# A recurrence with a feed-forward network in its gaps: VectorE's pieces in another order

**Trace summary.** How to read it: one execution, slowest core, us unless ns; L and a number is a source line. 1 busy time by engine, 2 the same in 40 slices (tenths; PEclk the granted TensorE clock), 3 DMA queues, 4 the chain that set the end, 5 groups by cost and what they waited for, 6 DMA issues and landing times.

```text
span 1532.2 us, 104479 instructions
## 1 busy us (share of the span) xinstructions
PE 1454.9 (95%) x40972; PEld 1311.8 (86%) x40972; DVE 1274.7 (83%) x7840; ACT 1226.6 (80%) x8832; POOL 463.3 (30%) x1541
## 2 busy tenths in 40 slices
PE   1299999999999999999999999999999999999997
PEld 0299889998989989899989988998898989899886
DVE  6888888888888888888888888888888888888874
ACT  4788888888888888888888888888888888888862
POOL 0033333333333333333333333333333333333320
PEclk9999999999999999999999999999999999999999
DMA  9200000000000000000000000000000000000001
GB/s 361 117 4 4 4 5 4 5 5 18 5 19 4 5 18 5 18 5 18 4 5 19 4 18 4 19 5 18 5 4 19 5 18 5 19 4 5 18 4 36
DMA packets 9633, 33.07 MB, mean 22 GB/s; under 512 B 945, under 2 KB 1201, under 8 KB 7986
## 3 DMA queue, kind: packets, MB, share of 16 engines
q1 hardware_dynamic: 9138, 26.40, 4.7%
HBM read 22.20 MB, written 4.19 MB: 17 GB/s over the span
## 4 chain that ended last, share of the span: by engine, by line
PE 82%; DVE 10%; ACT 3%; DMA 3%; issue 2%; DVEq 0%; SPq 0%; ACTq 0%
PE rec L510 49%; PE ps_gate L581 11%; PE ps_up L581 10%; PE ps_y L598 10%; DVE r L801 3%; PE ps_had L547 2%; DMA wd_buf<-in_w_gate 2%; ACT t_parts L401 2%; DVE t_parts L731 2%; DVE rec L782 1%; DVE rec L762 1%; DVE wd_buf L810 1%; ACT t_full L404 1%; DVE wu_lo L700 1%; DVE wg_lo L700 1%
## 5 line engine op out<-in xcount | busy, mean ns | idle before, releaser
L510 PEld LDWEIGHTS rec<-t_parts,c_lo 128*128 128x128 f16 x16384 | 499.7, 96 | 155.1 <-ACT t_parts L401 99.8
L401 ACT ACTIVATE t_parts<-r 128x16 f16<-128x16 f32 x2048 | 425.0, 208 | 247.5 <-DVE r L801 213.7
L510 PE MATMUL rec<-t_parts,c_lo 128*128 128x32 f16 x16384 | 582.9, 177 | 24.8 <-ACT t_parts L401 22.5
L510 PE MATMUL rec<-t_parts,c_hi 128*128 128x32 f16 x16384 | 581.4, 177 | 1.9 <-DVE t_parts L731 0.8
L510 PEld LDWEIGHTS rec<-t_parts,c_hi 128*128 128x128 f16 x16384 | 496.4, 96 | 3.9 <-DVE t_parts L731 3.7
L731 DVE TENSOR_TENSOR t_parts<-t_full,t_parts 128x16 f16<-128x16 f32 x2048 | 359.2, 175 | 149.0 <-ACT t_full L404 147.3
L801 DVE TENSOR_REDUCE r<-rec 128x16 f32<-128x64 f32 x2048 | 430.1, 223 | 52.3 <-PE rec L510 13.2
L404 ACT ACTIVATE t_full<-r 128x16 f32<-128x16 f32 x2048 | 408.4, 199 | 0.0
L933 POOL TENSOR_TENSOR p_terms<-p_terms,track 128x96 f32<-128x96 f32 x256 | 98.9, 386 | 337.3 <-ACT p_terms L416 337.3
L598 PE MATMUL ps_y<-wd_buf,hid_hi 128*128 128x512 f16 x512 | 193.7, 379 | 0.2 <-ACT hid_hi L441 0.2
L939 POOL TENSOR_TENSOR r_rest<-p_terms,r_terms 128x96 f32<-128x96 f32 x256 | 99.1, 387 | 230.6 <-ACT r_terms L420 219.3
(11 more groups left out here) (114 smaller groups left out, 2312.5 us busy)
## 6 DMA issues: line engine op xcount, KB each, us to landing
raw<-in_w_down SPq DMA_DIRECT2D x2, 2048.0 KB, 12.8
track<-in_w_up SPq DMA_DIRECT2D x1, 4096.0 KB, 18.7
wd_buf<-in_w_gate SPq DMA_DIRECT2D x1, 4096.0 KB, 27.7
x_res<-in_x_rows SPq DMA_DIRECT2D x16, 256.0 KB, 3.5
out_rows<-y_sb SPq DMA_DIRECT2D x16, 256.0 KB, 2.2
track<-in_x_state SPq DMA_DIRECT2D x1, 3840.0 KB, 13.9
wd_buf<-in_coupling SPq DMA_DIRECT2D x1, 1024.0 KB, 5.5
track<-in_x_state SPq DMA_DIRECT2D x1, 256.0 KB, 2.7
```

What stands on the lines that cost most here:

```text
L401: act.activation(t_parts[:, i % 2, 2 * x:2 * x + 2, 0, :], half(r[:, i, :], x).rearrange("p (k b) -> p k b", b=B), ACT.Tanh, scale=AQ[i] / ...
L510: done = pe.matmul(wide[h][:, 0:copies, 0:moving, o:o + B], w[:, kt, a * P:(a + 1) * P], src.broadcast_to((P, copies, moving, B)), start=( ...
```

**Starting point.**

| what | before |
|---|---|
| time, median of 3 runs | 1534.39 us (1533.75 to 1534.99) |
| time of the profiled execution | 1533.99 us |
| its span | 1532.2 us |
| TensorE matmul busy | 1454.9 us (95%) |
| VectorE busy | 1274.7 us (83%), 7840 instructions |
| ScalarE busy | 1226.6 us (80%) |
| granted TensorE clock | 0.997 |
| reduces (L801) between 300 and 1300 us, two a stage | 1447, that is 1.382 us a stage |
| VectorE's waits for `t_full` in that stretch | 103.6 us, 538 times |
| stage interval, most stages | 1.36 us |
| the same, 8 stages a chunk with four rotation matmuls each | 1.42 us |
| the same, stage 0 with a first-part `rotated_low` of 128 columns (reduce 858.38 to 859.83) | 1.45 us |
| the same, stage 0 with the first output piece of a chunk (TensorE 804.00 to 805.47) | 1.47 us |

**Computes.**

```python
# scan over T = 256 steps, state q, p of 8 x 512; four derivatives a step (Runge-Kutta)
dq = q - q ** 3 / 3.0 - p + drive + tanh(q) @ coupling.T + bias
dp = EPSILON * (q + ALPHA - BETA * p)
q, p = clip(q + DT/6 * (dq1 + 2*dq2 + 2*dq3 + dq4)), clip(p + DT/6 * (...))
# over all 2048 rows of the trace of q (512 wide, INTER = 2048)
x = fwht(q_trace * SU_ug) / SCALE
x_up   = x @ W_up.T   * (Wscale_ug[:INTER] * SCALE)
x_gate = x @ W_gate.T * (Wscale_ug[INTER:] * SCALE)
h = fwht(silu(x_gate) * x_up * SU_dp) / SCALE
out = x_in + h @ W_down.T * (Wscale_dp * SCALE)
```

**Change tried.**

`base` goes behind the second `t_low` and no longer waits for the second half of `r`, which ScalarE's tanh, waited for by `t_low`, implies. `hidden` (stage 1) and `hidden_low` (stage 3) go from behind the stage's pieces to in front of them. The first part's two `rotated_low` pieces go from stage 0 to the front of stage 2 of the same steps. The second part's one piece of 256 columns becomes two of 128, at the end of stage 3 of step 18 and of stage 0 of step 19. Output is made in 8 pieces of 64 columns instead of 16 of 32: `output_scaled` at the end of stage 0, `output` in front of stage 2 of the same step. The semaphore counts follow.

```diff
-Y_PARTS = 16
+Y_PARTS = 8
...
-                        pe.wait_ge(xlo_ready, 3 * c + 2 * part)
+                        pe.wait_ge(xlo_ready, 4 * c + 2 * part)
...
-                        pe.wait_ge(xlo_ready, 3 * (c + 1))
+                        pe.wait_ge(xlo_ready, 4 * (c + 1))
...
                 def base():
-                    if i:
-                        dve.wait_ge(r_ready[i][1], now)
...
                 t_low(i, 0, now)
+                t_low(i, 1, now)
                 base()
-                t_low(i, 1, now)
                 cubic()
...
-            def ffn(n, s, recur):
+            def ffn_early(n, s, recur):
+                g = unit(n, HID_LAG)
+                if g is not None and s == 1:
+                    hidden(g, recur)
+                if g is not None and s == 3:
+                    hidden_low(g, recur)
+                if s == 2:
+                    for part in range(Y_PARTS):
+                        c = in_chunk(n, Y_FROM + part)
+                        if c is not None and c < CHUNKS - 1:
+                            output(c, part)
+                    for x in range(2):
+                        c = in_chunk(n, XHI_AT[0] + 1 + x)
+                        if c is not None:
+                            rotated_low(c, 0, 2 * x, 2)
+
+            def ffn_late(n, s):
                 if 2 <= n <= IT + 1:
                     down_low(n - 2, s)
                 if s == 0:
                     if 2 <= n < 6:
                         hidden_scales(n - 2)
-                    for x in range(2):
-                        c = in_chunk(n, XHI_AT[0] + 1 + x)
-                        if c is not None:
-                            rotated_low(c, 0, 2 * x, 2)
-                    c = in_chunk(n, XHI_AT[1] + 1)
-                    if c is not None:
-                        rotated_low(c, 1, 0, KT)
-                    for part in range(Y_PARTS + 1):
-                        c = in_chunk(n, Y_FROM + part)
-                        if c is None or c == CHUNKS - 1:
-                            continue
-                        if part:
-                            output(c, part - 1)
                     for part in range(Y_PARTS):
                         c = in_chunk(n, Y_FROM + part)
                         if c is not None and c < CHUNKS - 1:
...
-                g = unit(n, HID_LAG)
-                if g is not None and s == 1:
-                    hidden(g, recur)
-                if g is not None and s == 3:
-                    hidden_low(g, recur)
+                for x, (after, slot) in enumerate(((0, 3), (1, 0))):
+                    c = in_chunk(n, XHI_AT[1] + after)
+                    if c is not None and s == slot:
+                        rotated_low(c, 1, 2 * x, 2)

             def body(n, recur):
...
                 for s in range(STAGES):
+                    ffn_early(n, s, recur)
                     if recur:
                         stage(s, now, now * 2 * SW, now * SW, n == 0 and s == 0)
-                    ffn(n, s, recur)
+                    ffn_late(n, s)
                     if recur:
                         next_r(s, now)
```

**Outcome.** Run time went down by 0.58%.

| what | before | after |
|---|---|---|
| median | 1534.36 us (1533.75 to 1534.99, 4 runs) | 1525.50 us (1525.38 to 1525.63, 4 runs) |
| ratio after / before | | 0.9942 (95% interval 0.9930 to 0.9954) |
| span of the profiled execution | 1532.2 us | 1523.8 us |
| recurrence: first reduce of the first stage to first reduce of the last | 1415.20 us | 1409.68 us |
| from that last reduce to the end | 48.64 us | 45.68 us |

The change gained 8.9 us (0.58%). In the profiled executions 5.5 us of it lie in the recurrence and 3.0 us behind it.

What follows compares the result with a forecast made beforehand. The prediction took the loop of reduce, tanh and thirty-two matmuls, not VectorE, to bound ordinary stages. Its terms: 1534.4 - 1.9 (net of chunk places) - 0.8 (late base) - 2.4 (end) = 1529.3 us, range 1525.5 to 1533.5.

Steps and rivals of the forecast that it cites:

- An ordinary stage gains nothing: Most of the 1024 recurrence stages: reduces stay 1.36 us apart, so moving hidden pieces and base gives nothing there.
- Places in stage 0: Stage 0 savings: whole rotated low part 3.3 us, first-part rotation pieces 2.9 us, waiting first output piece 1.4 us.
- halved it fits: Stage 0 with the whole 256-column rotated low part, interval 1.59 us: halving it saves about 0.22 x 15 = 3.3 us.
- The half moved to stage 3 waits for `xh_hi`: Stage 3 of the step before: waiting for ScalarE's xh_hi pushes the reduce about 0.38 us, 15 times, 5.7 us back.
- A late base is worth 0.8 us: Base behind the second low part: no longer holds that part when VectorE's issue hiccups, 0.8 us saved.
- The end: 2.4 us: Kernel's end: eight pieces remove the 1.33 us x_res wait and shorten both sets, saving about 2.4 us.
- The risk: Stages 1 and 3: hidden piece delays first low part, stalling matmuls 0.02 us each; 10 us, 1539.5 us; slower 0.10.

**Why the prediction was right in direction and short in size.**

I forecast 1529.3 us, 5.1 us faster; it came to 1525.5 us, 8.9 us faster, at the low edge of my range of 1525.5 to 1533.5.

**The main cause.** The gain comes from making the output in eight pieces a chunk and not sixteen. That constant alone, in the kernel before, gave a ratio of 0.9931; with the add also taken to the front of stage 2 it gave 0.9933, 10.2 us less, against 0.9942 for the whole change. Sixteen pieces filled stage 0 of all 16 steps. There they met the rotated pieces in three stages of a chunk, and in a fourth the first scaled piece waited for the add right before it (0.09 to 0.23 us each). They also ran on to the end, where VectorE waited 1.33 us for `x_res`, loaded only when the previous chunk was out. Eight pieces fill eight steps in a row and end before any of these places.

The rest of the change nearly cancels. Base, the hidden pieces and the first part's rotated pieces in their new places together gave 2.0 us (1524.1 us with the output change alone, 1522.1 with all but the split). Splitting the second rotated piece and moving half of it took 3.4 us back (1522.1 to 1525.5). Of the order, base is what counts: with base and its wait alone put back into the kernel after, it took 1529.5 us, 4.0 more. The parts do not simply add, because a late base makes the whole rotated piece cost 1.3 us more (0.5 to 1.8).

- *An ordinary stage gains nothing, because VectorE is not its limit.* Right: 1.36 us before and after, while VectorE's waits for the full tanh between 300 and 1300 us fell from 103.6 to 12.4 us.
- *Places in stage 0: 3.3 us at the whole rotated piece, 2.9 at the first-part pieces, 1.4 at the first output piece, 7.6 in all.* Right in amount, 3.2 + 2.4 + 1.8 = 7.4 us. Wrong in cause for the first, so that its amount is luck: I put the gain down to the halving ("halved it fits"). With only the output changed the whole piece fits as well (0.5 us over in the run, where it had been 3.1). The halving bought nothing that the fewer output pieces had not bought already. Nor did the move of the first-part pieces to stage 2: left in stage 0, with only the output changed, they cost 0.4 us over in the run, and moved 0.8.
- *The half moved to stage 3 waits for `xh_hi`: 5.7 us back.* Right: its stage takes 1.80 us, and 5.2 us are lost over the run. With the second piece whole again the kernel was 3.4 us faster.
- *A late base is worth 0.8 us, since it no longer holds the second low part when VectorE pauses.* This is the step that failed, a term of the sum that was far too small. With base put back the kernel was 4.0 us slower, so the term is short by 3.2 us of the 3.8 by which the whole forecast was. The pauses were more than I had taken from the few stages that I looked at, and I missed a second kind of delay altogether: `base` waits for GpSimd, whose `p_terms` is 0.28 us late in one step of every 32. In front of the second low part, `base` handed that lateness to the matmuls, 1.9 us in the run; behind it, the same lateness costs 0.04. Counted over eight kernels, the four with base between the low parts have 25 to 29 stages held up (6.2 to 7.1 us), the four with base behind have 4 to 9 (1.1 to 2.7 us), and 1.0 us is lost again in the first steps. For GpSimd's share the mechanism is shown. For the pauses it is shown only that there are fewer and that none falls between the low parts any more; the wait that went with the move may be the reason as well as the order.
- *The end: 2.4 us.* Right: 7.2 us from the start of the last scaled pieces became 4.7. Another 0.5 us went between the last reduce and these pieces.
- *The risk: the hidden piece, 0.34 us in a gap of 0.2, delays the first low part and stalls the matmuls.* It did not. The low part starts 0.27 us after the hidden piece (880.20 to 880.47 in the kernel after), and stage 1 keeps its 1.36 us. The opposite order is what stalls: base late with the hidden piece still behind it made stage 1 longer by 0.02 to 0.03 us on the mean.

What stays open: what makes the pauses of VectorE and the lateness of GpSimd, and how much of the 4.0 us is base's order and how much the removed wait. Two kernels with the same number of instructions (eight pieces, with and without the add moved), run on different chips, share 15 held-up stages, of 17 in the one and 21 in the other, GpSimd's eight left out; the kernel before shares 3 of its 17 with them. That speaks for the place in the program, and not chance, as what sets most of them. I made no run that moves them on purpose. The Trainium skill, "Runtime: NRT & Kernel Launch", section "Instruction fetch mechanics", says that an engine's instructions are refilled in blocks of 256 and that crossing a block's end is mostly hidden; no run here shows whether these pauses are such crossings.

**What to carry to other kernels.**

When an engine works in program order for a tight loop, an instruction that waits for a third engine should stand behind the one that the loop waits for, even if it would fill a gap where it stands: the gap was worth 0.06 us to what follows, but each of GpSimd's eight late starts cost 0.23 us in front and next to nothing behind. What follows behind it must get that room back, here by moving the hidden piece in front.

When side work comes in pieces, make fewer and wider ones that end before the next kind of side work begins: it is not the mean load that costs, but the few stages in which two kinds of side work meet. And before a piece is split to fit, look whether the neighbour that crowds it is about to leave; a half that is moved to where its input is not ready costs more (0.32 us a chunk) than the whole one did.

**What the runs showed of the hardware.**

- VectorE overlaps neighbouring instructions much more than their durations say: `hid` has 0.34 us in the trace, but the reduce behind it starts 0.26 us after it, and eight adds of 128x64 take 1.16 us though one alone has 0.21. Sixteen of 128x32 took 1.72 us. From the two, one more instruction costs about 0.1 us at 32 columns and 0.135 at 64, so 32 columns add some 0.03 us and the rest is fixed. The Trainium skill, "Vector Engine (DVE) Microarchitecture Reference", in its paragraph "Rate slope and fixed cost", gives 1.04 ns a column and about 75 ns an instruction; the slope agrees with these rows (0.03 us for 32 columns), and the fixed part comes out as 0.07 us here.
- A pause of VectorE of 0.25 to 0.3 us costs its full length between the two low parts (0.31 us at 855.02 in the kernel before) and in front of the first reduce (0.30 us at 1149.68 in the kernel after). In 27 stages of the four kernels with base behind, the second reduce comes 0.10 to 0.15 us late and the stage is 0.09 to 0.14 us too long; the trace shows no more than that of what happened there.
- GpSimd's start was late by 0.28 to 0.30 us in the same eight steps of seven of the eight kernels, whose VectorE streams differ, and in seven of these eight steps of the last one (base put back). The GpSimd program is the same in all of them.
